# A graph attention layer on one core: head products, logits and neighbour maxima placed anew around the counting of edges

## The chip, the cores and the metric

The kernel runs on one core of one Trainium2 chip. The time is device microseconds of one launch, of which several are timed; the profile is of one further execution. TensorE multiplies matrices, VectorE, ScalarE and GpSimd work element by element, and SyncE issues most transfers. Each engine runs its own instructions in order and waits on semaphores for the others.

## The reference

A layer norm feeds three graph attention layers over 1,250 nodes and 20,000 edges (and a loop at each node); their outputs are joined, projected and added to x, and a second part routes each node to two of eight small experts. Cut to the part that matters here:

```python
def gat_conv(x, src, dst, W, a_src, a_dst, b):
    h = (x @ W).reshape(N, H, C)          # N 1250, H 4 heads, C 192
    as_n = (h * a_src).sum(-1)
    ad_n = (h * a_dst).sum(-1)
    e = jax.nn.leaky_relu(as_n[src] + ad_n[dst], NEG_SLOPE)
    m = jax.ops.segment_max(e, dst, num_segments=N)
    p = jnp.exp(e - m[dst])
    s = jax.ops.segment_sum(p, dst, num_segments=N)
    alpha = p / (s[dst] + 1e-16)
    out = jax.ops.segment_sum(alpha[:, :, None] * h[src], dst, num_segments=N)
    return out.reshape(N, H * C) + b

x1 = jax.nn.relu(x @ W_ah + b_ah)
xs = [jax.nn.relu(gat_conv(x1, src, dst, W, a_s, a_d, b)) for W, a_s, a_d, b in ...]   # three layers
```

## The kernel before

The graph is made dense: `CT` holds for each pair of nodes how often that edge occurs. The order of all work is written out by hand, engine by engine; semaphores tie the engines together. After the layer norm and `x1` come these stages.

**Counting.** The edges are sorted into 98 groups of 256. For each group VectorE builds one-hots (`onehots`), TensorE multiplies them into two PSUM banks (four matmuls in L658), which keep adding up over the groups, and ScalarE stores both banks to `CT` (`count_store`, L967) before TensorE may add the next group. Two other jobs ride along.
- *Head products* h = x1 W for three layers: 60 half tiles (125 rows by 384 columns, `h_half`, L643), each of six accumulating passes; one pass follows each group, two matmul instructions in the trace. A finished half is stored by ScalarE to `hsbuf` (`h_store`, L951) and sent to `h_rows` in DRAM.
- *Logit weights* W a, so that the logits of all heads come from x1 directly: VectorE multiplies a 128 by 768 block of W by the row `aB` (`logit_products`, L1250), ScalarE sums it over the columns of each head (`logit_weights`, four activations in L902). 12 of the 36 blocks are summed earlier; 24 are in this stage. A product waits until the sum two before it is done.

**Masks.** VectorE takes differences in `CT` and writes a 0/1 mask for each of ten tiles, TensorE transposes it (L678), VectorE makes `NEG` from it (L1305). Between the transposes TensorE makes the logit rows in 18 passes (L686), ScalarE stores them to `Lr` (L992), and SyncE writes them to DRAM and loads them back one row at a time, broadcast over partitions (`load_row`, L391).

**Maxima.** `neighbour_max(n)` (L1316, VectorE) takes one head's logit row and one tile of `NEG`, ten calls to a row; rows 0 to 11 are four heads of three layers. `uv_columns(l)` turns a layer's maxima into columns, TensorE transposes them (`uv_transposes`, L707), ScalarE stores `UVr`, SyncE sends it to DRAM (`store_uv`) and loads a head's `hs`, `uB`, `vB` (`load_head`). Meanwhile TensorE makes the remaining 42 half tiles.

**Attention.** 120 units, ten per head: `exponent(u)` on VectorE (`tt`, L1351), `exponential(u)` on ScalarE (L1004), `probs(u)` on VectorE (`pr`, L1359), then twenty matmul instructions on TensorE (L739). The maxima of the third layer are spread over the first 66 units; eight of them come before. `exponent(2)` waits for all head products, since `tt2` lies over their operands. On ScalarE:

```python
            for i in range(3 * HU // 4 + 3, HU - 3):
                h_store(i)
...
            exponential(0)
            for i in range(HU - 3, HU):
                h_store(i)
```

`HU` is 60. A half tile i waits on TensorE until the store of half i-2 has emptied its bank.

## Time and profile before

| | |
|---|---|
| median of 3 runs | 1437.8 us (1437.16 to 1442.79) |
| the profiled execution | 1444.17 us, of which its span is 1442.4 |
| mean granted TensorE clock | 0.952 of full speed |
| busy share of the span | TensorE 89%, its weight loads 74%, VectorE 69%, ScalarE 39%, GpSimd 8% |
| chain that ended last | TensorE 55%, VectorE 19%, DMA 9% |

The shares are means over stages with different limits. The time of one stage is set by the engine whose work, or whose wait, ends last in it; the chain that ended last is followed back from the last instruction and names it. Full speed of TensorE is 2.4 GHz, and a granted clock of 0.50 is its lower level, 1.2 GHz.

### The profile page before, as it was taken

The page shows a single profiled execution, that of the slowest core. Times are in us where ns is not written, and L with a number is a line of the kernel's source. Part 1 is how long each engine was busy: PE and PEld are TensorE (multiplying, and loading weights), DVE is VectorE, ACT ScalarE, POOL GpSimd, SP SyncE. Part 2 cuts the span into 40 slices and gives each one's busy share as a digit, 9 for nine tenths or more (in the row PEclk, how much of TensorE's full clock was granted, in tenths as well). Part 3 has the DMA queues.
Part 4 walks back from the last instruction along what each step waited for, and adds up shares of the span by engine and source line. Part 5 has one row for each costly group of instructions (what it writes and reads, how often), then busy time and mean ns, then how long its engine had stood idle before and what let it go on. Part 6 is the DMA issues. An engine that isn't in the chain of part 4 may idle for free.

```text
span 1442.4 us, 18281 instructions
## 1 busy us (share of the span) xinstructions
PE 1282.3 (89%) x6649; PEld 1067.9 (74%) x6649; DVE 998.4 (69%) x2004; ACT 562.7 (39%) x1206; POOL 119.9 (8%) x123
## 2 busy tenths in 40 slices
PE   3989888789999979999999999999899996799993
PEld 2544544454555558899988999989899996798893
DVE  6999777656599499999998889865433346444440
ACT  4232576760111134454545454553111111455451
POOL 3100000000000000000000000000000000254551
PEclk8999999999999989999999999999999997799996
DMA  8000401000422432224231824215333333698965
GB/s 241 24 1 1 169 17 44 17 22 12 171 86 87 147 103 56 70 63 127 65 117 34 312 68 134 84 56 135 89 110 85 108 85 119 168 225 183 234 123 139
DMA packets 94032, 148.95 MB, mean 103 GB/s; under 512 B 32730, under 2 KB 62762, under 8 KB 93878
## 3 DMA queue, kind: packets, MB, share of 16 engines
q1 hardware_dynamic: 71553, 111.84, 25.0%
q0 software_dynamic: 7040, 22.50, 7.8%
q10 hardware_dynamic: 15348, 13.44, 3.0%
q8 instruction: 53, 0.87, 0.2%
q14 instruction: 38, 0.30, 0.1%
HBM read 107.55 MB, written 44.05 MB: 105 GB/s over the span
## 4 chain that ended last, share of the span: by engine, by line
PE 55%; DVE 19%; DMA 9%; issue 6%; ACT 6%; POOL 2%; ACTq 2%; SPq 1%; POOLq 0%; DVEq 0%
PE PS L739 17%; PE PS L814 12%; PE PS L643 11%; DVE pr L1359 4%; DVE junk L1316 4%; DVE tt L1351 3%; PE PS L658 2%; DMA wslot<-token_weights,weightI 2%; PE PS L616 2%; DVE put L1237 2%; PE PS L849 2%; ACT wjunk L902 2%; PE PS L851 2%; PE PS L850 2%; ACT CT L967 2%
## 5 line engine op out<-in xcount | busy, mean ns | idle before, releaser
L739 PE MATMUL PS<-hs,pr 125*125 125x193 f32 x2400 | 406.8, 330 | 21.5 <-DVE pr L1359 15.3
L739 PEld LDWEIGHTS PS<-hs,pr 125*125 125x125 f32 x2400 | 394.3, 189 | 31.1 <-issue 16.1
L643 PE MATMUL PS<-W,x1T 128*125 128x384 f32 x720 | 255.3, 496 | 1.1 <-ACT x1T L928 0.7
L1004 ACT ACTIVATE ex<-tt,as 125x1250 f32<-125x1250 f32 x120 | 158.0, 1344 | 117.7 <-DVE tt L1351 117.7
L1316 DVE CUSTOM_DVE_ANT_0 junk<-asB,NEG 125x1250 bf16<-125x1250 f32 x120 | 168.4, 1455 | 46.7 <-DMA asB<-logit_rows 46.5
L643 PEld LDWEIGHTS PS<-W,x1T 128*125 128x125 f32 x720 | 132.8, 192 | 73.7 <-issue 2.5
L1359 DVE SCALAR_TENSOR_TENSOR pr<-ex,CT 125x1250 f32<-125x1250 f32 x120 | 174.6, 1456 | 15.8 <-ACT ex L1004 12.0
L1351 DVE SCALAR_TENSOR_TENSOR tt<-uB,as,vB 125x1250 f32<-125x1250 f32 x120 | 181.6, 1514 | 0.0
L1449 DVE TENSOR_TENSOR EBl<-EBs,EBh 128x375 fp32r<-128x375 f32 x60 | 32.9, 550 | 124.9 <-ACT EBh L1058 124.7
L658 PEld LDWEIGHTS PS<-oh_dst,oh_src 128*125 128x125 f16 x392 | 46.7, 141 | 84.8 <-ACT CT L967 73.0
L658 PE MATMUL PS<-oh_dst,oh_src 128*125 128x313 f16 x392 | 76.8, 321 | 30.4 <-ACT CT L967 30.0
L1058 ACT ACTIVATE EBh<-EBs 128x375 fp32r<-128x375 f32 x60 | 31.2, 520 | 177.6 <-PE PS L814 110.3
L616 PE MATMUL PS<-xnT,W 128*128 128x417 f32 (+1 forms) x216 | 94.6, 544 | 6.5 <-DMA W<-in_L_gnn_W_ah_dram 6.5
L814 PE MATMUL PS<-Wol,EBh 128*125 128x384 f32 x360 | 95.8, 348 | 0.0
L967 ACT ACTIVATE CT<-PS 125x313 f32 x196 | 73.8, 427 | 46.1 <-PE PS L658 33.5
L951 ACT ACTIVATE hsbuf<-PS 125x384 f32<-125x384 f32 x60 | 29.2, 487 | 148.4 <-PE PS L643 147.3
L535 POOL IOTA rowc<- 128x24 f32 x1 | 0.3, 289 | 913.9 <-DVE zrow L1397 913.9
L1273 DVE TENSOR_SCALAR oh_dst<-iota,sorted 128x626 f16<-128x626 f16 x196 | 74.5, 380 | 0.0
L814 PEld LDWEIGHTS PS<-Wol,EBh 128*125 128x125 f32 x360 | 67.8, 193 | 0.0
L849 PE MATMUL PS<-XgTh,W1h 128*128 128x376 f32 x192 | 65.3, 340 | 1.1 <-DVE XgTl L1517 1.1
L1272 DVE TENSOR_SCALAR oh_src<-iota,sorted 128x125 f16<-128x125 f16 x196 | 49.8, 254 | 23.3 <-PE PS L658 22.9
L851 PE MATMUL PS<-XgTh,W1l 128*128 128x376 f32 x192 | 65.0, 338 | 0.0
(206 smaller groups left out, 1824.8 us busy)
## 6 DMA issues: line engine op xcount, KB each, us to landing
W1s<-in_L_ffn_W_dram SPq DMA_DIRECT2D x8, 1536.0 KB, 11.5
h_rows<-hsbuf ACTq DMA_DIRECT2D x60, 187.5 KB
hs<-h_rows SPq DMA_DIRECT2D x12, 937.5 KB
emb_t<-embT SPq DMA_DIRECT2D x6, 1875.0 KB, 13.9
EBs<-emb_t SPq DMA_DIRECT2D x60, 187.5 KB, 3.8
asB<-logit_rows SPq DMA_DIRECT2D x12, 625.0 KB, 5.4
uB<-uv_rows SPq DMA_DIRECT2D x12, 625.0 KB
vB<-uv_rows SPq DMA_DIRECT2D x12, 625.0 KB
```

The lines of the kernel that those rows point to most:

```text
L616: mm = pe.matmul(PS[:, 6 + u % 2, 0:cn], W[0][:, k, m * P:(m + 1) * P], xnT[:, k, c0:c0 + cn], start=(k == 0), stop=(k == KT - 1))
L643: mm = pe.matmul(PS[0:T, 6 + i % 2, 0:HALF], x1T[:, k, t * T:(t + 1) * T], W[b][:, k, c * HALF:(c + 1) * HALF], start=(k == 0), stop=(k == ...
L658: mm = pe.matmul(PS[0:T, c, 0:BANK], oh_src[n % OH][:, :], oh_dst[n % OH][:, c * BANK:(c + 1) * BANK], start=(g == 0 and q == 0), stop=(q ...
L739: mm = pe.matmul(PS[0:T, b, r * 256:r * 256 + CP], pr[u % DEPTH][:, dt * T:(dt + 1) * T], hs[head % 2][:, st, :], start=(st == 0 and r == ...
L814: mm = pe.matmul(PS[0:T, 2 * (t % 2) + c, 0:HALF], stationary, moving[:, c * HALF:(c + 1) * HALF], start=(k == 0 and moving is Woh[k] and ...
L849: pe.matmul(out_, wh, xh, start=first, stop=False)
L851: return pe.matmul(out_, wl, xh, start=False, stop=last)
L967: act.activation(CT[:, ds(r, 1), c, :].rearrange("p o n -> p (o n)"), PS[0:T, c, 0:BANK], ACT.Copy).then_inc(s_cev, 1)
L1004: act.activation(ex[u % DEPTH][:, :], tt[u % DEPTH][:, :], ACT.Exp, bias=as2[:, u:u + 1]).then_inc(s_ex, 1)
L1316: v.tensor_tensor_reduce(junk[n % 2][:, :], asB[j % 2][0:T, :], NEG[:, dt, :], 1.0, -3.0e38, ALU.add, ALU.max, mx_all[:, dt, j:j + 1]).the ...
L1351: v.scalar_tensor_tensor(out=tt[u % DEPTH][:, :], in0=uB[head % 2][0:T, :], scalar=as8[:, u:u + 1], in1=vB[head % 2][0:T, :], op0=ALU.add, ...
L1359: v.scalar_tensor_tensor(out=pr[u % DEPTH][:, :], in0=ex[u % DEPTH][:, :], scalar=3.0e38, in1=CTf[:, st * CW:st * CW + N], op0=ALU.min, op ...
```

## The change

- `SUM_AFTER` replaces `PRODUCT_AFTER`: the 24 sums of logit weights stand after every second group (8, 10, ... 30, and 36, 38, ... 58) where they stood after every third (10 to 43, and 50 to 83).
- `passes_after`: three passes of head products follow the group behind a group with a sum, one follows the others, none follows groups 62 to 79.
- Groups 62 to 79 are followed by one pass of the logit rows each (`logit_pass`), into PSUM banks 2, 3 and 5; `Lr` is stored after each sixth.
- The mask stage has two passes of head products ahead of each mask's transposes. So 18 half tiles done by the end of the masks become 26, and 34 follow where 42 did.
- The uv columns of the first layer are transposed after half 42, not 48, and `store_uv(0)` stands behind logit row 5 instead of 6 in SyncE's queue; the second load of W stands behind the first two rows.
- Sixteen maxima of the third layer, not eight, come before attention, and the first `exponent` comes behind them.

```diff
         H_FIRST = 1
-        H_COUNTED = H_FIRST + -(-NG // KT)
+        SUM_AFTER = {(8 if n < 2 * KT else 12) + 2 * n: 2 * KT + n for n in range(4 * KT)}
+        LOGITS_FROM = 62
+
+        def passes_after(g):
+            if LOGITS_FROM <= g < LOGITS_FROM + 3 * KT:
+                return 0
+            return 3 if g - 1 in SUM_AFTER else 1
+
+        PASSES = [0]
+        for g_ in range(NG):
+            PASSES.append(PASSES[-1] + passes_after(g_))
+        MASK_PASSES = 2
+        H_COUNTED = H_FIRST + -(-PASSES[NG] // KT)
+        H_MASKED = H_FIRST + -(-(PASSES[NG] + MASK_PASSES * NT) // KT)
+        UV0_AT = 42
         UNITS = HEADS_ALL * NT
...
         PRODUCT_COLUMN = {36 + 8 * n: n for n in range(2 * KT)}
-        PRODUCT_LEAD = -2
-        PRODUCT_AFTER = {10 + 3 * n + (4 if n >= 2 * KT else 0): 2 * KT + n for n in range(4 * KT)}
         X_AFTER_PLACE = {1: 7, 5: 8, 11: 9}
...
         M2_STEPS = 66
+        LOGIT_BANKS = (2, 3, 5)
         M2 = HEADS * NT
-        M2_BEFORE = 8
+        M2_BEFORE = 16
         UV2_STEP = M2_STEPS + 3
...
             load_a_rows(2)
-            sp.wait_ge(s_h, 2 * NT)
-            load_w(2)
             sp.wait_ge(s_lre, 3)
...
                              embT[:, :, :]).then_inc(s_ed, 16)
-            for j in range(HEADS + 3):
+            for j in range(2):
+                load_row(j)
+            sp.wait_ge(s_h, 2 * NT)
+            load_w(2)
+            for j in range(2, HEADS + 2):
                 load_row(j)
...
             load_head(0)
-            for j in range(HEADS + 3, 2 * HEADS + 2):
+            for j in range(HEADS + 2, 2 * HEADS + 2 + M2_BEFORE // NT):
                 load_row(j)
...
                 load_head(head)
-                if head in (3, 5):
-                    load_row(2 * HEADS + head // 2 + 1)
+                if head == 3:
+                    load_row(3 * HEADS - 1)
                 if head % 2 == 0 and head >= 4:
...
                 b = (l + 1) % 2
-                if t == 0 and c == 0:
+                if t == 0 and c == 0 and 0 in ks:
                     pe.wait_ge(s_w[b], 16 * (l // 2 + 1))
...
                         mm.then_inc(s_h, 1)
+
+            def h_passes(p0, p1):
+                for p in range(p0, p1):
+                    h_half(H_FIRST + p // KT, [p % KT])
+
+            def logit_pass(q):
+                c, k = divmod(q, KT)
+                c0, cn = CHUNKS[c]
+                mm = pe.matmul(PS[0:2 * HEADS_ALL, LOGIT_BANKS[c], 0:cn], wa[:, k, :], x1T[:, k, c0:c0 + cn],
+                               start=(k == 0), stop=(k == KT - 1))
+                if k == KT - 1:
+                    mm.then_inc(s_lr, 1)
             pe.wait_ge(s_x1e, 3 * KT)
...
                             mm.then_inc(s_cb, 1)
-                h_half(H_FIRST + g // KT, [g % KT])
-            for k in range(NG % KT, KT):
-                h_half(H_FIRST + NG // KT, [k])
+                if g == LOGITS_FROM:
+                    pe.wait_ge(s_wa, LAYERS)
+                if LOGITS_FROM <= g < LOGITS_FROM + 3 * KT:
+                    logit_pass(g - LOGITS_FROM)
+                h_passes(PASSES[g], PASSES[g + 1])
...
                     for k in range(5):
-                        mm = pe.transpose(PSB[0:T, 4 + half, k * 126:k * 126 + T],
+                        mm = pe.transpose(PSB[0:T, half, k * 126:k * 126 + T],
                                           maskb[s % 2][:, (5 * half + k) * T:(5 * half + k + 1) * T], identb[0:T, 0:T])
...
             pe.wait_ge(s_cev, 2 * NG)
-            pe.wait_ge(s_wa, LAYERS)
-            masked = 0
-            for c, (c0, cn) in enumerate(CHUNKS):
-                for k in range(KT):
-                    mm = pe.matmul(PS[0:2 * HEADS_ALL, c, 0:cn], wa[:, k, :], x1T[:, k, c0:c0 + cn],
-                                   start=(k == 0), stop=(k == KT - 1))
-                    if k == KT - 1:
-                        mm.then_inc(s_lr, 1)
-                    if k % 2:
-                        mask_transposes(masked)
-                        masked += 1
-            for s in range(masked, NT):
+            for s in range(NT):
+                h_passes(PASSES[NG] + MASK_PASSES * s, PASSES[NG] + MASK_PASSES * (s + 1))
                 mask_transposes(s)
+            h_passes(PASSES[NG] + MASK_PASSES * NT, KT * (H_MASKED - H_FIRST))
...
             for t in range(NT):
-                mm = pe.transpose(PS[0:T, 3, t * 24:(t + 1) * 24], Lr[:, t * T:(t + 1) * T],
+                mm = pe.transpose(PS[0:T, 4, t * 24:(t + 1) * 24], Lr[:, t * T:(t + 1) * T],
                                   ident[0:2 * HEADS_ALL, 0:2 * HEADS_ALL])
             mm.then_inc(s_lc, 1)
-            i = H_COUNTED
+            i = H_MASKED
...
                     mm.then_inc(s_uvt, 1)
-            while i < 3 * HU // 4 + 3:
+            while i < UV0_AT:
                 h_half(i)
...
                 h_store(i)
+            def logit_store(c):
+                c0, cn = CHUNKS[c]
+                act.wait_ge(s_lr, c + 1)
+                act.activation(Lr[:, c0:c0 + cn], PS[0:2 * HEADS_ALL, LOGIT_BANKS[c], 0:cn], ACT.Copy).then_inc(s_lre, 1)
             act.wait_ge(s_gb, 1)
             bucket_of = group_bucket(0)
+            stored = H_FIRST
             for g in range(NG):
...
                     bucket_of = group_bucket(g + 1)
-                if g in PRODUCT_AFTER:
-                    logit_weights(PRODUCT_AFTER[g])
-                if g % KT == KT - 1:
-                    h_store(H_FIRST + g // KT)
-            h_store(H_COUNTED - 1)
-            for c, (c0, cn) in enumerate(CHUNKS):
-                act.wait_ge(s_lr, c + 1)
-                act.activation(Lr[:, c0:c0 + cn], PS[0:2 * HEADS_ALL, c, 0:cn], ACT.Copy).then_inc(s_lre, 1)
-            for i in range(H_COUNTED, 3 * HU // 4 + 3):
+                if g in SUM_AFTER:
+                    logit_weights(SUM_AFTER[g])
+                while stored < H_FIRST + PASSES[g + 1] // KT:
+                    h_store(stored)
+                    stored += 1
+                if LOGITS_FROM <= g < LOGITS_FROM + 3 * KT and (g - LOGITS_FROM) % KT == KT - 1:
+                    logit_store((g - LOGITS_FROM) // KT)
+            for i in range(stored, UV0_AT):
                 h_store(i)
             uv_store(0, 0)
-            for i in range(3 * HU // 4 + 3, HU - 3):
+            for i in range(UV0_AT, HU - 3):
                 h_store(i)
...
                     onehots(GROUP * g + q)
-                if g - PRODUCT_LEAD in PRODUCT_AFTER:
-                    logit_products(PRODUCT_AFTER[g - PRODUCT_LEAD])
+                if g + 2 in SUM_AFTER:
+                    logit_products(SUM_AFTER[g + 2])
             v.wait_ge(s_cev, 2 * NG)
...
                         v.tensor_scalar(NEG[:, 5 * half_:5 * half_ + 5, t * T:(t + 1) * T],
-                                        PSB[0:T, 4 + half_, 0:630].rearrange("p (k n) -> p k n", k=5)[:, :, 0:T],
+                                        PSB[0:T, half_, 0:630].rearrange("p (k n) -> p k n", k=5)[:, :, 0:T],
                                         1.0, BIG, ALU.subtract, ALU.mult).then_inc(s_neg, 1)
...
                     v.reciprocal(rs[:, 2 * b:2 * b + 2], den[:, 2 * b:2 * b + 2]).then_inc(s_rs, 1)
-            exponent(0)
-            issued = 1
             for n in range(M2_BEFORE):
...
             done = M2_BEFORE
+            exponent(0)
+            issued = 1
             for u in range(UNITS):
```

Left out: the transposed logits move to another bank.

TensorE, while counting: `oh_dst` and `oh_src` are one-hots (eight buffers each), four rows with them are one group, and `W1,x1T` is a pass of head products. Before, at groups 20 and 21:

```order
L643 MATMUL PS<-W1,x1T 125x384
L658 MATMUL PS<-oh_dst0,oh_src0 125x313
L658 MATMUL PS<-oh_dst1,oh_src1 125x313
L658 MATMUL PS<-oh_dst0,oh_src0 125x313
L658 MATMUL PS<-oh_dst1,oh_src1 125x313
L643 MATMUL PS<-W1,x1T 125x384
L658 MATMUL PS<-oh_dst2,oh_src2 125x313
```

Now, at the same groups:

```order
L658 MATMUL PS<-W1,x1T 125x384 x3
L685 MATMUL PS<-oh_dst0,oh_src0 125x313
L685 MATMUL PS<-oh_dst1,oh_src1 125x313
L685 MATMUL PS<-oh_dst0,oh_src0 125x313
L685 MATMUL PS<-oh_dst1,oh_src1 125x313
L658 MATMUL PS<-W1,x1T 125x384
L685 MATMUL PS<-oh_dst2,oh_src2 125x313
```

Group 19 has three passes behind it, since group 18 has a sum; group 20 has one.

SyncE's queue from the loads of the last `aB` on, before (`asB` is a broadcast row of logits):

```order
L364 DMA aB<-in_L0_gnn_a_dst2_dram 128x768
L368 DMA W1<-in_L0_gnn_W2_dram 128x6x768
L383 DMA logit_rows<-Lr 24x1250
L391 DMA asB0<-logit_rows 128x1250
L391 DMA asB1<-logit_rows 128x1250
L391 DMA asB0<-logit_rows 128x1250
```

And now:

```order
L377 DMA aB<-in_L0_gnn_a_dst2_dram 128x768
L394 DMA logit_rows<-Lr 24x1250
L402 DMA asB0<-logit_rows 128x1250
L402 DMA asB1<-logit_rows 128x1250
L381 DMA W1<-in_L0_gnn_W2_dram 128x6x768
L402 DMA asB0<-logit_rows 128x1250
```

The load of W, which waits for 20 finished half tiles, moved behind the write of the logits and the first two rows.

VectorE where attention begins. Before, the first exponent `tt0` stands ahead of the eight maxima of the third layer, two rows each:

```order
L1330 SCALAR_TENSOR_TENSOR UV1<-logitc,zz 125x10x4
L1333 TENSOR_SCALAR as8<-logitc 125x10x4
L1333 TENSOR_SCALAR as2<-logitc 125x10x4
L1341 MEMSET hs0 125x10
L1351 SCALAR_TENSOR_TENSOR tt0<-uB0,as8,vB0 125x1250
L1316 ISA junk0,mx_all<-asB0,NEG 125x1250
```

Now it stands behind the last of sixteen, next to the second:

```order
L1340 ISA junk1,mx_all<-asB1,NEG 125x1250
L1340 ISA mx_all 125x1
L1375 SCALAR_TENSOR_TENSOR tt0<-uB0,as8,vB0 125x1250
L1375 SCALAR_TENSOR_TENSOR tt1<-uB0,as8,vB0 125x1250
L1383 SCALAR_TENSOR_TENSOR pr0<-ex0,CT 125x1250
L1375 SCALAR_TENSOR_TENSOR tt2<-uB0,as8,vB0 125x1250
```

Eight maxima more, and all sixteen, are now ahead of the first exponent.

## Rows read from the trace of the kernel before

**Rows 1.** Busy time of two stages: engines, granted clock, DMA share and GB/s

```profile
core 0: us, PE busy (x) PEld busy (x) DVE busy (x) ACT busy (x) POOL busy (x), PEclk, DMA share, GB/s
158.30:323.70 165.40, 134.96 (x591) 80.14 (x590) 111.96 (x401) 115.06 (x405) 0.00 (x0) 0.96 0.17 57
...
525.30:788.00 262.70, 249.61 (x1510) 240.97 (x1510) 253.87 (x284) 126.77 (x165) 0.00 (x0) 0.99 0.27 79
```

**Rows 2.** ScalarE in order of time, count stores: start, us, what [idle before, releaser]

```profile
160.53 0.75 ACT L967 ACTIVATE CT<-PS 125x313 f32 x2 [1.49 <-issue]
...
178.62 0.75 ACT L967 ACTIVATE CT<-PS 125x313 f32 x2 [0.74 <-PE PS L658]
...
181.82 0.75 ACT L967 ACTIVATE CT<-PS 125x313 f32 x2 [0.35 <-PE PS L658]
...
313.13 0.75 ACT L967 ACTIVATE CT<-PS 125x313 f32 x2 [0.65 <-ACT hsbuf L951]
...
321.35 0.75 ACT L967 ACTIVATE CT<-PS 125x313 f32 x2 [0.65 <-ACT hsbuf L951]
322.86 0.75 ACT L967 ACTIVATE CT<-PS 125x313 f32 x2 [0.75 <-PE PS L658]
```

**Rows 3.** TensorE in order of time, around a sum

```profile
179.74 0.81 PE L643 MATMUL PS<-W,x1T 128*125 128x384 f32 x2
181.21 0.79 PE L658 MATMUL PS<-oh_dst,oh_src 128*125 128x313 f16 x4 [0.66 <-ACT CT L967]
```

**Rows 4.** VectorE in order of time, 160 to 500 us

```profile
167.99 0.96 DVE L1250 TENSOR_TENSOR wprod<-W,aB 128x768 f32<-128x768 f32 x1 [1.71 <-DMA W<-in_L_gnn_W_dram]
...
236.03 0.96 DVE L1250 TENSOR_TENSOR wprod<-Wt,aB 128x768 f32<-128x768 f32 x1 [4.64 <-issue]
...
323.65 0.88 DVE L1287 TENSOR_TENSOR CT<-CT 125x626 int16<-125x626 int16 x2 [5.64 <-ACT CT L967]
...
327.85 0.88 DVE L1305 TENSOR_SCALAR NEG<-PS 125x625 bf16<-125x625 bf16 x2 [0.84 <-PE PS L678]
...
347.96 0.88 DVE L1305 TENSOR_SCALAR NEG<-PS 125x625 bf16<-125x625 bf16 x2 [0.27 <-PE PS L678]
376.94 1.46 DVE L1316 CUSTOM_DVE_ANT_0 junk<-asB,NEG 125x1250 bf16<-125x1250 f32 x1 [28.11 <-DMA asB<-logit_rows]
...
434.39 1.46 DVE L1316 CUSTOM_DVE_ANT_0 junk<-asB,NEG 125x1250 bf16<-125x1250 f32 x1 [0.25 <-DVE as L1333]
...
494.27 1.46 DVE L1316 CUSTOM_DVE_ANT_0 junk<-asB,NEG 125x1250 bf16<-125x1250 f32 x1 [18.36 <-DMA asB<-logit_rows]
```

**Rows 5.** The chain that ended last, in order of time: start, us, what

```profile
316.56 0.53 PE PS L658 x4
317.09 0.65 PE PS L643 x2
...
325.87 1.51 PE PS L686 x4
...
350.02 119.04 PE PS L643 x360
...
481.79 12.45 DMA asB<-logit_rows
...
522.34 1.44 DVE tt L1351
```

**Rows 6.** TensorE in order of time, the start of attention and units 86 to 103

```profile
513.09 4.13 PE L643 MATMUL PS<-W,x1T 128*125 128x384 f32 x12 [0.39 <-ACT hsbuf L951]
525.29 5.62 PE L739 MATMUL PS<-hs,pr 125*125 125x193 f32 x20 [8.06 <-DVE pr L1359]
...
535.51 6.80 PE L739 MATMUL PS<-hs,pr 125*125 125x193 f32 x40 [0.27 <-DVE pr L1359]
...
845.79 59.47 PE L739 MATMUL PS<-hs,pr 125*125 125x193 f32 x360
```

**Rows 7.** ScalarE in order of time, the store behind the first exponential

```profile
512.57 0.47 ACT L951 ACTIVATE hsbuf<-PS 125x384 f32<-125x384 f32 x1
```

**Rows 8.** Busy time right behind the masks, columns as in rows 1

```profile
350.00:353.00 3.00, 3.00 (x6) 1.76 (x6) 0.00 (x0) 0.00 (x0) 0.00 (x0) 0.50 0.00 0
```

More of the change, by code:

```diff
@@ L1323, in uv_columns @@
                     v.wait_ge(s_lc, 1)
-                    link(v.tensor_copy(logitc[:, :, :], PS[0:T, 3, 0:240].rearrange("p (t c) -> p t c", c=24)))
+                    link(v.tensor_copy(logitc[:, :, :], PS[0:T, 4, 0:240].rearrange("p (t c) -> p t c", c=24)))
                 ad = logitc[:, :, (2 * l + 1) * HEADS:(2 * l + 2) * HEADS]
```

## The prediction

> **What bounds the kernel now.** I read the busy time by stage first, then the chain of waits, then single engines in order of time. Four stages touch the change: counting, which begins its last store of counts at 322.86 us [rows 2]; the mask stage up to 348.84, the end of VectorE's last NEG [rows 4]; neighbour maxima (VectorE) beside head products (TensorE); and attention, which starts at 525.29 [rows 6]. The reader is to see that different engines end them. In counting, TensorE idles 30 of 165 us [rows 1] while ScalarE sums logit weights: two groups with a sum between them take 3.20 us (178.62 to 181.82 [rows 2]), and TensorE waits 0.66 us in them [rows 3]. After the masks VectorE stands 28.11 us for the first row of logits, and 18.36 us more for row 7, which is queued behind the first head's loads [rows 4]. Meanwhile TensorE grinds 42 half tiles of head products; the 30 before the transposes of the uv columns take 119.04 us [rows 5]: 3.87 us each, and about 3 more because the first ran at a granted clock of 0.50 [rows 8]. Those transposes release the uv store, the head load and then row 7, issued at 481.79 and landed 12.45 us later [rows 5]. So the later maxima are held up by TensorE's place in its products.
>
> **Counting after the change.** Prices: four count matmuls 0.53 us, one head pass 0.65 us [rows 5]. I sum over 97 intervals from one group's store to the next.
> - Plain groups, one pass: 31 x 1.37 (8.22 us for six groups, half-tile store included: 313.13 to 321.35 [rows 2]) = 42.5.
> - 24 pairs (a group with a sum, then one with three passes). Before, the pass behind the sum's second group started at 179.74 and counts began again at 181.21 [rows 3], so 0.82 us were free behind it; two more passes take 1.30. TensorE becomes the bound: 2 x 0.53 + 4 x 0.65 = 3.66, times 24 = 87.8.
> - Half-tile stores: 96 passes finish 16 halves. A store holds ScalarE 0.5 us, and the next count store starts another 0.65 later [rows 2, 7]. Where the third pass of a group finishes a half (8 times) the store begins only when TensorE is free, so the next counts come about 0.7 us late; where the first pass does (8 times) some 0.27. Together 7.8.
> - 18 logit groups: a 417-column pass costs 0.755 (two in 1.51 us [rows 5]), so 1.29 a group = 23.2, and three stores of Lr at 0.5 = 1.5.
> - Two loads are met earlier. The first W1 product stood until 167.99 for its weights; its place is now two groups sooner, and the one-hots behind it on VectorE come about 1.2 us late. The first product of layer 2 was held 4.64 us by the loads of aB that follow a sum [rows 4]; there VectorE has less lead now, so I charge 2.
>
> Sum 42.5 + 87.8 + 7.8 + 24.7 + 3.2 = 166.0, against 162.3 before (160.53 to 322.86 [rows 2]): counting gets 3.7 us longer and holds 30 more head passes and all 18 logit passes.
>
> **Masks.** VectorE's chain is the bound: 25.2 us for ten tiles (323.65 to 348.84), whose first NEG waited 0.84 us for TensorE, which was finishing passes [rows 4]. Two head passes in place of two logit passes are 0.2 us cheaper per tile and hidden by that chain. The masks end at 348.84 + 3.7 - 0.84 = 351.7.
>
> **Maxima and products.** Rows 0 and 1 of logits are loaded while counting, so the 28.11 us wait goes whole. The times run on so:
> - TensorE: masks 351.1, the two passes left 352.4, logit transposes 354.2 (they stood between the last mask transposes and 350.02 before, 1.8 us), 16 halves at 3.87 plus 3 at the lower clock: 419.1. From there to the issue of the next row took 12.7 before (the 119.04 us end at 469.06; issue at 481.79 [rows 5]): 431.8, landing 444.3.
> - VectorE: a maximum takes 1.38 (30 of them from 434.39 to 475.91, where the wait of 18.36 begins), and 40 with the uv columns behind them 57.45 (376.94 to 434.39 [rows 4]): 409.2, 20 more maxima 436.8, then it waits for row 6 until 444.3: of the 18.36 us, 7.5 are left. 20 maxima 471.9, columns 1.6, 16 maxima (eight more than before) 495.6, the first exponent tt 1.44 [rows 5]: 497.0.
>
> **A new wait.** The first exponent now stands behind all sixteen maxima. On ScalarE the stores of halves 57 to 59 are queued behind the first exponential, and half 59 on TensorE needs the store of 57. Before, this cost 0.39 us: exponential, store at 512.57, product at 513.09 [rows 6, 7]. Now half 58 is done at about 486 and TensorE stands 13 us: exponential 1.3, store 0.5, half 59 starts at 498.8. After 8.06 us of standing the first attention unit took 5.62 us against 3.4 a little later, and behind the masks the granted clock was 0.50, the lower level of 1.2 GHz [rows 6, 8]. So I price half 59 at 6.9 us, not 3.9: 505.7. Behind it queue the first attention unit and, through the wait for all products, VectorE's third exponent. The Trainium skill, "TensorE: Matmul & The Clock Gate", section "Architectural detail: the array is 16× 32×32, not 1× 128×128", says ScalarE's queue is strict FIFO; the 0.39 us wait agrees. Could the store pass the exponential, half 59 would be done by 490 and attention would start after VectorE's first product at about 500, six us sooner.
>
> Attention starts at 505.7 against 525.29. The first unit takes 3.4 us where it took 5.62. VectorE then needs tt, pr, tt, tt, a maximum, pr before unit 2, six steps of about 1.4: 514.3 against 535.51 [rows 6]. Gain there 21.2.
>
> **Attention.** Eight maxima fewer take 8 x 1.38 = 11.0 us from VectorE over 66 units, where TensorE idles 13.1 of 262.7 us [rows 1]. Per unit VectorE then has 1.44 + 1.4 + 0.5 (24 maxima over 66 units) = 3.3 us, and TensorE 3.30 (18 units in 59.47 us [rows 6]); with either's small extras they are nearly even, so some waits stay. Bounds 0 and 11.0; I take 7.7. Nothing after unit 66 is touched.
>
> **Sum:** 21.2 + 7.7 = 28.9 us off a span of 1442.4 (1444.17 us with what lies around it): 1413.5, or 1415.3. The median of the runs is 1437.8, so I predict 1409.
>
> **The rivals.**
> - *Counting is longer.* Each product waits for the sum two before it, now four groups back, and the one-hots behind it are needed about 0.2 us after they are ready by my clock; a pair could cost what it did (3.20 us [rows 2]) plus both extra passes in full, 4.5 instead of about 4.0. 24 x 0.5 = 12: 1421.
> - *Attention gives nothing back*, since TensorE is as tight as VectorE: 1417.
> - *More gain.* Row 6 lands so fast that nothing of VectorE's 7.5 us wait is left, and half 59 runs at the full clock, 3 less: 10.5 in all, 1398.5.
> - *Early logits bring nothing*: if the maxima still began 28 us after the masks, VectorE would be at the sixteenth maximum at 516, attention would start near 526 and only the eight maxima would pay: 1430 to 1438. Against it: the queue's order puts the logit write and two rows ahead of the weight load.
> - *Slower.* The waits of the counting loop drop the clock to 1.2 GHz: each such pair costs 3.66 more, so eight of the 24 eat the whole gain and all cost 88 us: about 1497. For it: the granted clock after idle stretches [rows 8]. Against it: counting ran at 0.96 with longer waits than it will have [rows 1]. The Trainium skill's same page, section "HAM oscillation — how this bites in real kernels", describes a loop whose every round restarts at the lower clock after its wait; the 0.96 does not agree for this loop.
>
> **How the numbers follow.** Forecast 0.55 (its own range 1402 to 1416), longer counting 0.14, nothing back in attention 0.12, more gain 0.12, early logits useless 0.03, slower 0.04. The range takes in the second to fourth: 1397 to 1423. About 0.5% (7 us) is what a measurement of this kernel can tell from no change; so faster 0.93, within it 0.03, slower 0.04.
>
> **What would show it.** Right: the last count store near 326.5 and a granted clock of at least 0.95 in counting; the first maximum right at the end of the masks, no 28 us wait; a single wait for logits of about 7 us near 437; a gap of some 13 us on TensorE released by a store of products, then a half tile at about 7 us; attention starting near 506, ending near 930. Wrong: sums and stores colliding on ScalarE so that a pair takes over 4.5 us; VectorE waiting long behind products; a late row 7 or 8; or attention keeping its 3.6 us a unit.

## The result and the profile after

The changed kernel takes 1416.48 us (median of 4 runs, 1413.96 to 1418.02), the kernel before 1438.62 (median of 4, the three runs named ahead of the prediction and one more). The ratio is 0.9846 (95%: 0.9826 to 0.9866): 22 us faster, by 1.5%. The profiled execution took 1418.02 us, its span is 1416.3.

Counting, ScalarE in order of time (in the new file the count store is L987, the sum L922, the half tile store L971 with its transfer in L974, the register load of the next bucket L978). Count stores but for one row; the second piece is a window on the chain of waits from 186 us on:

```profile
160.68 0.44 ACT L987 ACTIVATE CT<-PS 125x313 f32 x1 [1.56 <-issue]
...
171.18 0.43 ACT L987 ACTIVATE CT<-PS 125x313 f32 x1 [0.43 <-PE PS L685]
...
190.07 0.36 ACT L922 ACTIVATE wjunk<-wprod 128x192 bf16<-128x192 f32 x1 [0.69 <-issue]
...
222.59 0.76 ACT L987 ACTIVATE CT<-PS 125x313 f32 x2 [0.66 <-ACT hsbuf L971]
...
229.79 0.43 ACT L987 ACTIVATE CT<-PS 125x313 f32 x1 [0.66 <-ACT hsbuf L971]
...
281.12 0.43 ACT L987 ACTIVATE CT<-PS 125x313 f32 x1 [0.66 <-ACT hsbuf L971]
...
283.70 0.43 ACT L987 ACTIVATE CT<-PS 125x313 f32 x1 [0.34 <-PE PS L685]
...
310.56 0.43 ACT L987 ACTIVATE CT<-PS 125x313 f32 x1
...
334.14 0.76 ACT L987 ACTIVATE CT<-PS 125x313 f32 x2 [0.71 <-PE PS L685]
```

```profile
187.99 0.50 ACTq L974
...
188.63 0.07 ACT CT L987
188.70 0.06 issue
188.76 0.62 ACTq L978
189.38 0.39 issue
189.77 0.16 ACTq L978
```

Against [rows 2], counting lasts 173.5 us (160.68 to 334.14) where it lasted 162.3: 11.1 longer, not 3.7. The second piece shows where: behind the issue of a half tile's transfer stands a register load, and the next sum, which begins at 190.07, waits 0.69 us for it.

VectorE, in order of time:

```profile
359.22 1.46 DVE L1340 CUSTOM_DVE_ANT_0 junk<-asB,NEG 125x1250 bf16<-125x1250 f32 x1
...
448.95 1.46 DVE L1340 CUSTOM_DVE_ANT_0 junk<-asB,NEG 125x1250 bf16<-125x1250 f32 x1 [4.59 <-DMA asB<-logit_rows]
...
500.47 2.94 DVE L1375 SCALAR_TENSOR_TENSOR tt<-uB,as,vB 125x1250 f32<-125x1250 f32 x2
503.99 1.46 DVE L1383 SCALAR_TENSOR_TENSOR pr<-ex,CT 125x1250 f32<-125x1250 f32 x1 [0.59 <-PEq L748]
510.55 1.52 DVE L1375 SCALAR_TENSOR_TENSOR tt<-uB,as,vB 125x1250 f32<-125x1250 f32 x1 [5.10 <-PE PS L658]
```

Of the waits of [rows 4] the 28.11 us are gone, and of the 18.36 us 4.59 are left, now for row 6. TensorE, in order of time:

```profile
361.06 62.19 PE L658 MATMUL PS<-W,x1T 128*125 128x384 f32 x192
423.08 1.23 PE L727 MATMUL PS<-ident,UV 125*8 125x125 f32 x10
424.15 65.96 PE L658 MATMUL PS<-W,x1T 128*125 128x384 f32 x204
503.78 6.74 PE L658 MATMUL PS<-W,x1T 128*125 128x384 f32 x12 [13.67 <-ACT hsbuf L971]
510.35 3.43 PE L759 MATMUL PS<-hs,pr 125*125 125x193 f32 x20
...
520.02 5.17 PE L759 MATMUL PS<-hs,pr 125*125 125x193 f32 x30 [1.90 <-DVE pr L1383]
...
822.68 59.46 PE L759 MATMUL PS<-hs,pr 125*125 125x193 f32 x360
```

Busy time and granted clock, columns as in [rows 1]: counting, the last half tile, and the start behind the masks:

```profile
160.00:334.00 174.00, 162.67 (x677) 88.34 (x678) 111.24 (x397) 116.68 (x410) 0.00 (x0) 1.00 0.22 78
...
503.80:506.80 3.00, 3.00 (x5) 1.76 (x6) 1.46 (x1) 0.49 (x1) 0.00 (x0) 0.50 0.24 66
361.00:364.00 3.00, 3.00 (x11) 1.82 (x11) 3.00 (x5) 0.00 (x0) 0.00 (x0) 1.00 0.24 69
```

Unit 2 of attention starts at 520.02, where [rows 6] has 535.51: 15.5 us earlier. The eighteen units of 59.47 us start at 822.68 instead of 845.79, 23.1 earlier, so attention gave 7.6. In the two profiled executions 3 us more are gained behind that point, where the change touches nothing; the medians differ by 22.1 in all, so I count 23 and leave the 3 to the scatter between runs (4 us among the four).

### The profile page after: what moved, and what is told of

It reads as the page before. It is cut to its first block, busy times and chain, and to the rows that moved or that the text cites. A ratio compares the mean times of both kernels' runs of the same rounds, so it can differ in the third digit from the quotient of the medians.

```text
span 1416.3 us, 18280 instructions
## 1 busy us (share of the span) xinstructions
PE 1272.2 (90%) x6649; PEld 1057.6 (75%) x6649; DVE 999.1 (71%) x2004; ACT 561.9 (40%) x1206; POOL 120.1 (8%) x123
## 4 chain that ended last, share of the span: by engine, by line
PE 48%; DVE 24%; DMA 9%; issue 7%; ACT 6%; POOL 2%; ACTq 2%; POOLq 0%; SPq 0%; DVEq 0%
PE PS L759 19%; PE PS L834 12%; DVE junk L1340 9%; DVE pr L1383 3%; DMA wslot<-token_weights,weightI 2%; DVE tt L1375 2%; ACT wjunk L922 2%; PE PS L631 2%; DVE put L1261 2%; PE PS L869 2%; PE PS L685 2%; PE PS L871 2%; PE PS L870 2%; ACT CT L987 1%; DMA W<-in_L_gnn_W_ah_dram 1%
## 5 line engine op out<-in xcount | busy, mean ns | idle before, releaser
L759 PE MATMUL PS<-hs,pr 125*125 125x193 f32 x2400 | 401.2, 329 | 10.8 <-DVE pr L1383 5.6
L658 PE MATMUL PS<-W,x1T 128*125 128x384 f32 x720 | 251.4, 491 | 14.7 <-ACT hsbuf L971 13.7
L685 PEld LDWEIGHTS PS<-oh_dst,oh_src 128*125 128x125 f16 x392 | 43.5, 135 | 69.9 <-ACT CT L987 58.8
L987 ACT ACTIVATE CT<-PS 125x313 f32 x196 | 73.3, 426 | 43.5 <-PE PS L685 30.8
L971 ACT ACTIVATE hsbuf<-PS 125x384 f32<-125x384 f32 x60 | 29.3, 489 | 139.4 <-PE PS L658 138.4
```

What stands on the lines that cost most here:

```text
L658: mm = pe.matmul(PS[0:T, 6 + i % 2, 0:HALF], x1T[:, k, t * T:(t + 1) * T], W[b][:, k, c * HALF:(c + 1) * HALF], start=(k == 0), stop=(k == ...
L685: mm = pe.matmul(PS[0:T, c, 0:BANK], oh_src[n % OH][:, :], oh_dst[n % OH][:, c * BANK:(c + 1) * BANK], start=(g == 0 and q == 0), stop=(q ...
L759: mm = pe.matmul(PS[0:T, b, r * 256:r * 256 + CP], pr[u % DEPTH][:, dt * T:(dt + 1) * T], hs[head % 2][:, st, :], start=(st == 0 and r == ...
L987: act.activation(CT[:, ds(r, 1), c, :].rearrange("p o n -> p (o n)"), PS[0:T, c, 0:BANK], ACT.Copy).then_inc(s_cev, 1)
```

## The experiments

Twelve kernels ran. Each ratio is to runs of the kernel before that were taken along with it (medians 1439.5 to 1440.2), and each kernel was also profiled. The median of the changed kernel was 1416.48. Differences of 4 to 5 us between two of these kernels are near what four runs can tell: the intervals of their ratios touch or overlap. So where such a difference is explained below, it rests on the waits in the traces as much as on the medians.

| kernel | median us | ratio to the kernel before (95%) |
|---|---|---|
| exponent first | 1411.80 | 0.9817 (0.9793 to 0.9842) |
| logits late | 1416.13 | 0.9844 (0.9813 to 0.9875) |
| two passes | 1411.71 | 0.9811 (0.9780 to 0.9842) |
| register load late | 1409.14 | 0.9802 (0.9776 to 0.9827) |
| queue order only | 1438.55 | 0.9994 (0.9982 to 1.0007) |
| one pass | 1439.43 | 0.9998 (0.9984 to 1.0012) |
| row 6 only | 1412.67 | 0.9804 (0.9772 to 0.9836) |
| three edits | 1400.97 | 0.9732 (0.9713 to 0.9752) |
| three edits, two passes | 1406.50 | 0.9772 (0.9747 to 0.9797) |
| three edits, eight maxima | 1411.43 | 0.9818 (0.9783 to 0.9853) |
| three edits, logits late | 1404.44 | 0.9745 (0.9710 to 0.9781) |
| three edits, GpSimd issues | 1391.38 | 0.9682 (0.9650 to 0.9715) |

### Which part of the change carries the gain

**One pass behind each sum, the rest of the change kept.**

```diff
-            return 3 if g - 1 in SUM_AFTER else 1
+            return 1
```

> The changed kernel with one pass behind each sum in place of three: the early logits, SP's order and sixteen maxima stay, 48 passes (8 half tiles) leave counting. Theory: the change lives from the products that counting holds. Without them the first maximum still begins at the end of the masks and counting is no longer than 162 us (11 less), but the uv transposes come about 31 us of products later less those 11, so VectorE waits some 25 us for row 6, TensorE's last half ends about 20 us later, and the time is 1428 to 1436. Rival: counting's length is what costs, and the row wait is hidden: under 1418.

1439.43 us: nothing of the gain is left, more than I expected to lose. TensorE and VectorE in order of time:

```profile
353.82 93.14 PE L658 MATMUL PS<-W,x1T 128*125 128x384 f32 x288
446.80 1.23 PE L727 MATMUL PS<-ident,UV 125*8 125x125 f32 x10
...
542.58 17.59 PE L759 MATMUL PS<-hs,pr 125*125 125x193 f32 x106 [1.90 <-DVE pr L1383]
```

```profile
472.37 1.46 DVE L1340 CUSTOM_DVE_ANT_0 junk<-asB,NEG 125x1250 bf16<-125x1250 f32 x1 [35.25 <-DMA asB<-logit_rows]
```

The first maximum came right behind the masks, and the time gained there went into a wait of 35.25 us for row 6, because 24 half tiles instead of 16 stood ahead of the uv transposes. Unit 2 starts 7 us later than before the change, and attention, which gave 9.2 us here (its eighteen units start at 843.71), makes that good. I had put the row wait 10 us too low. Counting lasts 166.5 us (160.39 to 326.90), where I had said at most 162: the changed kernel's 48 more passes, 31 us of products, make it only 7.0 us longer. So the products in counting are needed for the gain. Whether they would give it without the earlier uv transposes and the sixteen maxima was not run.

**The order of SyncE's queue alone, in the kernel before** (SP is SyncE, here and in the rows).

```diff
-            sp.wait_ge(s_h, 2 * NT)
-            load_w(2)
             sp.wait_ge(s_lre, 3)
...
-            for j in range(HEADS + 3):
+            for j in range(2):
+                load_row(j)
+            sp.wait_ge(s_h, 2 * NT)
+            load_w(2)
+            for j in range(2, HEADS + 3):
                 load_row(j)
```

> The kernel before with only SP's order changed: the wait for half tile 20 and the load of layer 2's weights stand behind the logit write and rows 0 and 1, not ahead of them. Question: what made the 28.11 us wait for the first row? Theory: that queued wait. Half 20 is done only behind the masks, then the weights, the write and the row follow in turn; without it VectorE's wait falls to 12 us or less (the logits themselves are stored right behind the masks). But TensorE's products decide when attention starts, so what VectorE gains turns into a longer wait for row 7 (18.36 us, then about 35), and the time stays within 3 us of the kernel before (1436 to 1442). Rival: the first row's wait stays over 20 us because write and row themselves take it; or the time falls by over 7 us, if VectorE was the bound after all.

1438.55 us, no change. SP's queue in the kernel before, in order of time (start, us to issue), then VectorE in this one:

```profile
360.73 0.38 SPq L368 DMA_DIRECT2D W<-in_L_gnn_W_dram  x1
361.15 0.56 SPq L383 DMA_DIRECT2D logit_rows<-Lr  x1
370.62 0.82 SPq L391 DMA_DIRECT2D asB<-logit_rows  x2
```

```profile
351.19 1.46 DVE L1318 CUSTOM_DVE_ANT_0 junk<-asB,NEG 125x1250 bf16<-125x1250 f32 x1 [4.45 <-DMA asB<-logit_rows]
...
491.74 1.46 DVE L1318 CUSTOM_DVE_ANT_0 junk<-asB,NEG 125x1250 bf16<-125x1250 f32 x1 [41.59 <-DMA asB<-logit_rows]
```

So the 28.11 us were not the price of late logits. The logit write stood in SP's queue behind the wait for half tile 20 and a weight load. Two lines moved turn 28.11 into 4.45, and 18.36 into 41.59: 46.5 us of waiting in sum before, 46.0 now. TensorE's products set the end of both: its uv transposes start at 466.78 here and at 468.90 before.

**The logits late, the rest of the change kept.** The 18 passes go back between the mask transposes, with no head products there, and logit stores behind the half tiles' stores; their groups in counting become plain ones.

```diff
-            if LOGITS_FROM <= g < LOGITS_FROM + 3 * KT:
-                return 0
...
-        MASK_PASSES = 2
+        MASK_PASSES = 0
...
             for s in range(NT):
+                if s < NT - 1:
+                    logit_pass(2 * s)
+                    logit_pass(2 * s + 1)
                 mask_transposes(s)
```

> The changed kernel with the logit passes back in the mask stage, one before and one behind each mask transpose, and plain groups in their place in counting; no head products in the mask stage, logit stores behind it. The passes behind the sums stay three. Theory: the early logits carry the gain. VectorE's first maximum then begins some 25 us behind the masks instead of at once; the wait of 4.6 us for row 6 is gone in exchange, and counting is about 2 us shorter. So about 18 to 20 us slower than the changed kernel: 1435 (1429 to 1440), near the kernel before. Rival: the gain comes from the head products that counting now holds, and the wait for the first row is covered by them: then at most 5 us slower, under 1422.

1416.13 us, the changed kernel's time; my theory was 19 us off. VectorE, in order of time:

```profile
362.21 1.46 DVE L1339 CUSTOM_DVE_ANT_0 junk<-asB,NEG 125x1250 bf16<-125x1250 f32 x1 [3.34 <-DMA asB<-logit_rows]
```

It waits 3.34 us for row 0, begins 3.0 us later, and then does not wait for row 6. The two kernels above were thought of only after this result. The same edit on the three edits below, where no wait for row 6 is left:

> The three edits with the logit passes back in the mask stage. With late logits and none of the three edits, the first maximum came 3 us later and the time was the same, because a wait of 4.6 us for row 6 was there to take it in. That wait is gone with row 6 ahead of the uv store. Theory: nothing covers the 3 us now, so 2 to 5 us slower than the three edits alone: 1403 to 1406. Rival: late logits cost nothing, since counting gets that much shorter (1.8 us it was): within 1.5 us of 1401.

1404.44 against 1400.97: VectorE waits 3.42 us for row 0, and nothing later covers it. The medians say 3.5 us, while the intervals of the two ratios overlap. So early logits are worth some 3 us where nothing covers them, and in this change nothing.

### Why counting got longer

**The register load behind the sum.**

```diff
-                if g + 1 < NG:
-                    bucket_of = group_bucket(g + 1)
                 if g in SUM_AFTER:
                     logit_weights(SUM_AFTER[g])
+                if g + 1 < NG:
+                    bucket_of = group_bucket(g + 1)
```

> The changed kernel with ScalarE's register load for the next group's bucket moved from ahead of the logit-weight sum to behind it. Theory: the load is slow because it stands behind the issue of a half tile's transfer; a sum behind it starts 0.69 us late, 13 times in the trace with 0.4 us or more, and the sum then holds the next stores. Behind the sum the load is cheap, so counting is 5 to 9 us shorter than 173.5 us and the time about 1409 to 1412. Rival: the transfer's issue itself holds the queue and the load only shows it, or the load's fixed delay moves ahead of the next stores: counting within 2 us of 173.5, and the time within 2 us of 1416.5.

1409.14 us; counting lasts 166.6 us (160.72 to 327.28), 6.9 less. ScalarE in order of time around the same group:

```profile
187.48 0.49 ACTq L974 DMA_DIRECT2D h_rows<-hsbuf  x1
188.10 0.75 ACT L987 ACTIVATE CT<-PS 125x313 f32 x2 [0.65 <-ACT hsbuf L971]
188.74 0.36 ACT L922 ACTIVATE wjunk<-wprod 128x192 bf16<-128x192 f32 x1
```

The 0.69 us ahead of the sum are gone. Grouped by waits, ScalarE's sums waited for issue 13.0 us (24 times) in the changed kernel and not at all here; about half of that was time of the stage.

**Two passes behind a sum.**

```diff
-            return 3 if g - 1 in SUM_AFTER else 1
+            return 2 if g - 1 in SUM_AFTER else 1
...
-        UV0_AT = 42
+        UV0_AT = 38
```

> The changed kernel with two passes behind a group with a sum in place of three; 24 passes (4 half tiles) fewer lie in counting, and the uv columns' transposes stand behind half tile 38 instead of 42, so at the same distance behind the masks. It tells which engine paces the pairs. Theory TensorE: each pair gives a pass of 0.65 us back, counting is up to 15.6 us shorter (157.9 against 173.5), everything up to the maxima comes that much earlier, and the four halves are done while TensorE stands 13.67 us ahead of half 59, so they cost 0 to 2: about 1403 (1401 to 1409). Theory ScalarE: a pair (two pairs of stores of counts, a sum, a half tile store with its transfer's issue) takes its 4.28 us whatever TensorE does; counting stays within 3 us of 173.5 and the time within 3 of 1416.5.

Counting took 170.9 us, only 2.6 less, where TensorE as the pace would have given 15.6. The first twelve pairs take 50.9 us against 51.4, the second twelve 48.6 against 51.3. So ScalarE, not TensorE, sets the pace of most pairs, although TensorE is shown busy for 49.0 of the 51.4 us of the first twelve. Yet the time is 1411.71. The masks end 3.2 us earlier, and the four half tiles that left counting fill the time in which TensorE stood 13.67 us, so the last one runs without a stop and at the full clock. Both theories missed the time, and the one on ScalarE was right on counting.

### The waits behind the masks

**The first exponent ahead of the sixteen maxima.**

```diff
+            exponent(0)
+            issued = 1
             for n in range(M2_BEFORE):
                 neighbour_max(2 * M2 + n)
             done = M2_BEFORE
-            exponent(0)
-            issued = 1
```

> The changed kernel with the first exponent put back ahead of the sixteen maxima; nothing else differs. Theory: the wait of 13.67 us of TensorE for the store of products, and VectorE's stall of about 5 us for TensorE's last half behind it, come from that order. So the wait should be gone, the first attention unit should start before 506 us (510.35 in the changed kernel), and the time should be 4 to 5 us less: about 1412. Rival: VectorE, which carries the sum of all maxima and exponents, paces the attention stage, and only the place of the idle time moves: within 2 us of the changed kernel's 1416.5. If TensorE restarted at the low clock in another place, it would be up to 3 us slower than that.

1411.80 us, 4.7 less; in the trace unit 2 starts 5.7 us earlier. TensorE in order of time:

```profile
503.50 6.21 PE L759 MATMUL PS<-hs,pr 125*125 125x193 f32 x20 [10.73 <-DVE pr L1383]
...
514.31 26.41 PE L759 MATMUL PS<-hs,pr 125*125 125x193 f32 x160 [0.27 <-DVE pr L1383]
```

The wait for the store is gone and with it VectorE's 5.10 us. TensorE still stands, now for VectorE's first product of attention, and pays for the stop in its first unit: 6.21 us instead of 3.43.

**Row 6 ahead of the uv store in SP's queue.**

```diff
-            for j in range(2, HEADS + 2):
+            for j in range(2, HEADS + 3):
                 load_row(j)
             store_uv(0)
```

(and the later loop begins at HEADS + 3.)

> The changed kernel with row 6 alone issued ahead of the uv store. Theory: VectorE's wait of 4.59 us at 448.95 goes, the first exponent comes that much earlier and with it the store that TensorE waits for, so all of it is gained: 1412 (1411 to 1414). Rival: VectorE waits for the first head's columns or for TensorE instead, and the time stays within 1.5 us of 1416.5.

1412.67 us: the wait for row 6 is gone, and TensorE waits 9.01 us instead of 13.67.

### Together, and what is next

**The three edits above in one kernel.**

> The changed kernel with three edits: the first exponent ahead of the sixteen maxima, the register load behind the sum, and row 6 of the logits issued ahead of the uv store in SP's queue. If the three add up: 1416.5 less 4.7 (exponent), 7.4 (register) and 4.6 (the wait for row 6): 1400 (1397 to 1403), attention's first unit near 491 us. Rival: TensorE's products, done near 487, become the bound and cover the row's gain: 1403 to 1405.

1400.97 us. One by one they gave 7.3, 4.7 and 3.8, in sum 15.8; together 15.5. TensorE in order of time, the first unit of attention:

```profile
493.59 6.32 PE L759 MATMUL PS<-hs,pr 125*125 125x193 f32 x20 [6.18 <-DVE pr L1383]
```

**With two passes again** (the diff above):

> The same three edits with two passes behind a sum and the uv columns behind half 38. With the sums no longer late TensorE should pace the pairs, so now a pass less should shorten counting, where it gave only 3 us before. Theory: counting 150 to 158 us; VectorE comes 8 to 15 us earlier to the first exponent and then waits for TensorE, whose total of products is the same: the time is 0 to 5 us under that of the three edits alone. Rival: ScalarE, with two groups' stores, a sum and half tile stores, still takes its 4 us a pair: counting over 162 us and the same time within 2.

1406.50, slower by 5.5, which neither theory said. Counting shrinks to 162.8 us, but TensorE's last half tile ends at 497.5 instead of 487.4, and now VectorE waits for it (5.04 and 4.36 us). The stop that hid the four half tiles in the first try (13.67 us) is 6.18 us long in the three edits, and four half tiles are 15.5 us.

**With eight maxima ahead of attention** (M2_BEFORE = 8, row 10 loaded as in the three edits):

> The three edits with eight maxima of the last layer ahead of attention, as in the kernel before, and not sixteen. It measures what the eight maxima moved are worth. Theory: VectorE is the bound through the first 66 units and carries the same work either way; TensorE's products are done near 487 and VectorE would be ready near 481, so attention starts 5 to 6 us earlier and takes those back later by 8 times 1.38 us: 1401 to 1407. Rival: attention keeps some slack of its own and hides the maxima: 1394 to 1398.

1411.43, slower by 10.5; I had expected 0 to 6. VectorE in order of time:

```profile
519.32 1.52 DVE L1375 SCALAR_TENSOR_TENSOR tt<-uB,as,vB 125x1250 f32<-125x1250 f32 x1 [7.03 <-DMA vB<-uv_rows]
```

Attention starts at 485.90, 7.7 us earlier than with the three edits, but the load of head 1 comes too late. SyncE's queue (start, us to issue), with eight maxima and then in the kernel with the three edits:

```profile
501.15 0.32 SPq L402 DMA_DIRECT2D asB<-logit_rows  x1
501.70 0.28 SPq L414 DMA_DIRECT2D hs<-h_rows  x1
```

```profile
491.47 0.28 SPq L414 DMA_DIRECT2D hs<-h_rows  x1
```

The products are done at 485.9, so they are not what holds the load. Ahead of it in the queue stands row 10, whose buffer is free only when all ten maxima of row 8 are done, and two of these now come in attention, the last at 499.66. With sixteen maxima ahead of attention row 8 is done in time. So this kernel does not measure what the eight maxima are worth: it measures a place in SyncE's queue that the edit left as it was. Without the wait it would be 1404.4, an estimate (1411.43 less 7.03) inside what I expected; a kernel with row 10 behind head 1's load was not run.

**The half tiles' transfers issued by GpSimd.** In `h_store` the wait and the transfer go; GpSimd gets a loop:

```diff
+            for i in range(HU):
+                l, t, c = half_tile(i)
+                g.wait_ge(s_he, i + 1)
+                q0 = l * HEADS + c * HEADS // 2
+                g.dma_start(h_dram[q0:q0 + HEADS // 2, t * T:(t + 1) * T, :].rearrange("q p c -> p q c"),
+                            hsb[i % 4].rearrange("p (q c) -> p q c", q=HEADS // 2)).then_inc(s_hd[i % 4], 16)
```

> The three edits, and the transfers of the head products' half tiles are issued by GpSimd instead of ScalarE. In counting a half tile's store holds ScalarE 0.48 us and the transfer's issue another 0.50 with 0.13 behind it. Theory: the issue lies on the path of the pairs, so about 0.4 to 0.6 us for each of some 16 half tiles come off: counting 157 to 161 us instead of 166.4 and 1393 to 1396 us in all, where TensorE's products, then done some 6 us earlier as well, leave VectorE the bound. Rival: the issue falls into ScalarE's waits for TensorE, or GpSimd's way of issuing delays the freeing of the product buffers: counting over 164 us, time within 2 us of 1401 or above.

1391.38 us, 9.6 less than with the three edits, a little under the 1393 to 1396 that I expected, and the fastest kernel of this study: 3.2% under the kernel before. Counting lasts 160.3 us. ScalarE in order of time, then the issue on GpSimd:

```profile
186.70 0.49 ACT L978 ACTIVATE hsbuf<-PS 125x384 f32<-125x384 f32 x1 [0.53 <-PE PS L665]
187.09 0.75 ACT L990 ACTIVATE CT<-PS 125x313 f32 x2
```

```profile
L553 POOL DMA_DIRECT2D h_rows<-hsbuf x60 | 69.4, 1156 | 363.6 <-ACT hsbuf L978 363.6
```

The next count store follows the half tile's store at once, where it waited 0.65 us. An issue costs GpSimd 1.16 us, and nothing waits for it there.

## Why the prediction was right, and where it was off

1416.5 us lies in the range of 1397 to 1423, and half a us above the forecast's own range of 1402 to 1416. It is also the 1417 of the rival "attention gives nothing back", by chance: attention gave 7.6 us, so that rival's reason did not hold.

Forecast and measured, in the order of its sum:

| step | forecast | measured |
|---|---|---|
| counting | 166.0 | 173.5 |
| end of masks, first maximum | 351.7 | 359.2 |
| row 6 lands; wait for it | 444.3; 7.5 | 448.9; 4.59 |
| TensorE stands; half 59 starts, takes | 13; 498.8, 6.9 | 13.67; 503.78, 6.74 |
| attention starts; unit 2 | 505.7; 514.3 | 510.35; 520.02 |
| given back in attention | 7.7 | 7.6 |

**The counting term was mis-sized.** "24 pairs", with their half tile stores, was 95.6 us; the 48 groups took 102.7 (171.18 to 281.12, less the four groups without a sum from 222.59 to 229.79). I named TensorE the bound of a pair, at 3.66 us, with 0.7 us for a half tile store. A pair took 4.28, and ScalarE was the bound of most: its queue holds the sum behind a register load, which stands behind a transfer's issue. Moving that load gave 166.6 us of counting and 96.6 us for the pairs, near the forecast's 166.0 and 95.6, but that is partly luck. With a pass less in each pair as well (the three edits with two passes) the pairs still took 92.5, where TensorE as the bound would have taken 15.6 us off. Only with the issues on GpSimd did three passes fit into 90.0 us, 3.75 a pair. The 18 logit groups took 26.9 us (283.70 to 310.56), 2.2 more than the 24.7 charged with their stores. The rest of counting was 1.8 us shorter than charged. The clock was 1.00 throughout; the rival on the low clock did not come, and that on longer counting did in part: it had 12 us for a late sum, and named VectorE's one-hots as its cause.

**The wait for the first row.** The wait went whole, as forecast. The reason given was incomplete: the prediction led it from logits made while counting, and the kernel with late logits shows 3.34 us of wait. What removed the other 25 was the order of SyncE's queue, where the write no longer stood behind half 20 and a weight load. And the removal was worth nothing by itself. The rival "early logits bring nothing" had the right words and a wrong price (1430 to 1438): it let the maxima begin 28 us late.

**Maxima and products.** The sentence that the later maxima are held up by TensorE's place in its products is what the one-pass kernel shows: 8 half tiles, 31 us of work, stand in counting and make it 7.0 us longer. That is worth 24 us, and the medians differ by 23.0. Against the kernel before, counting got 11 longer: 20 us, and attention's 7.6, less 5 for the new stop, come near the gain of 22. This second account is an estimate, not a measurement of each part. The 3 us at the low clock behind the masks did not come; the window from 361 shows 1.00. This is why the miss of 7.5 us shrank to 4.6 at row 6. Why the clock was low there before stays open; the kernel with late logits has the old order of work there and takes the same 62.19 us for sixteen half tiles.

**The new wait** came as forecast, place, length and low clock (0.50, the level of 1.2 GHz). What it cost was smaller than its 13.67 us: the exponent's move gave 4.7 by the medians. On ScalarE's strict order, which the Trainium skill states in "TensorE: Matmul & The Clock Gate", section "Architectural detail: the array is 16× 32×32, not 1× 128×128", this trace agrees again: the store at 503.25 came right behind the exponential at 502.01, though the product that it stores was done before 490.11, the end of the half tile after it.

**Attention.** 7.6 against 7.7, but 7.7 was a choice between bounds of 0 and 11.0 with no sum behind it, so that it came so close is luck. From unit 2 to the eighteen units the kernels with one pass, with the first exponent moved and with row 6 alone gave 9.1 to 9.2. That VectorE keeps the pace through the first 66 units is not shown, since the kernel with eight maxima met another wait.

So the miss of 7.5 us on the median (1416.5 against 1409) is 5.7 us at unit 2: 7.5 from counting, 3 less since the low clock behind the masks did not come, and 1 more between the start of attention and unit 2. The remaining 1.8 are within the scatter between runs.

## What to carry to other kernels

Follow a wait back through the queue of the engine that issues the transfer: 28 us looked like the price of late data and were a queue's order, and removing them gave nothing until TensorE's work behind them had moved too. Where work is moved into another stage, sum up what the receiving stage's slowest engine does per round with everything that it issues, register loads and transfer issues included. A stop that is taken away may have been the cover of something else: the wait for row 6 covered the late logits' 3 us, and TensorE's stop covered four half tiles. So edits are to be tried again after each other. And when work moves behind a point, see which queue waits for it: two maxima moved into attention held back row 10, and behind it the load of head 1.

## What was not expected of the hardware

- A register load on ScalarE that stands behind a transfer's issue held the queue 0.62 us, then 0.39 and 0.16 more (188.76 to 189.93). With the load behind the sum, no sum waited for issue. Counting got 6.9 us shorter by it, with 24 sums.
- While counting, a transfer's issue takes ScalarE 0.50 us (0.26 behind the masks, as at 503.75 of the changed kernel), and the next count store waits 0.65 us. Issued by GpSimd it takes 1.16 us there; the median from issue to landing was 4.9 us. The Trainium skill, "SBUF — State Buffer", section "🔬 SBUF: two separate sides", warns that VectorE's 2-port operations can keep GpSimd from writing a transfer's descriptors. In this run no wait for that was seen: the 60 issues averaged 1.16 us, the longest 1.27, and the kernel was 9.6 us faster. Whether VectorE ran such operations at those moments is not shown.
- What TensorE does first after a stop of 6 us or more took 2 to 3 us longer in all these runs: the first unit 6.32 us instead of 3.43 behind 6.18 (three edits), 5.62 behind 8.06 (before), 6.21 behind 10.73 (exponent first), 5.40 behind 10.91 (late logits on the three edits), half 59 6.74 instead of 3.9 behind 13.67. The granted clock at the start of the first, third and last was 0.50. The longer stop did not cost more. Behind 1.90 us in the changed kernel the next eight units ran at their full speed (26.41 us), but in the kernel with the three edits and two passes they took 28.09 behind the same 1.90 us, at a granted clock of 0.61 at first; why is open.
